# The output bias of layer three: from a matmul of ones to a GpSimd add on x

**Profile.** One profiled execution on the slowest core, in us unless ns is written; L12 is line 12 of the kernel. 1 busy time (PEld: TensorE's weight loads), 2 busy tenths in 40 slices (PEclk: granted clock), 3 DMA queues, 4 the chain that ended last, 5 costly groups with the idle time before them and its releaser, 6 DMA issues. The chain is left out here.

```text
span 1807.0 us, 27780 instructions
## 1 busy us (share of the span) xinstructions
PE 1569.9 (87%) x10876; PEld 821.8 (45%) x10876; DVE 659.9 (37%) x1555; ACT 508.9 (28%) x822; POOL 653.3 (36%) x527
## 2 busy tenths in 40 slices
PE   3323999999999999999999999999999587777774
PEld 2123454545454545454444444444444354444442
DVE  3751112121222221212112222222221478888886
ACT  1720111111111111111122222322222255555553
POOL 0201324242424242424333333243332255555553
PEclk9985999999999999999999999999999798998996
DMA  5463213132222223231010111001100311111100
GB/s 121 150 205 95 60 37 112 37 99 50 94 54 94 55 77 71 72 77 54 1 55 24 32 54 54 26 27 54 54 24 0 88 39 49 50 50 49 33 31 35
DMA packets 121820, 110.43 MB, mean 61 GB/s; under 512 B 53456, under 2 KB 89936, under 8 KB 121207
## 3 DMA queue, kind: packets, MB, share of 16 engines
q1 hardware_dynamic: 108487, 104.88, 19.7%
q10 hardware_dynamic: 13232, 4.10, 1.1%
HBM read 72.17 MB, written 35.34 MB: 59 GB/s over the span
## 5 line engine op out<-in xcount | busy, mean ns | idle before, releaser
L1034 POOL TENSOR_TENSOR hidden_low<-hidden,hidden_high 128x512 f16<-128x512 f32 (+1 forms) x216 | 257.0, 1190 | 761.1 <-DVE hidden_high L1095 451.3
L983 ACT ACTIVATE hidden<-hidden_bank,b 128x512 f32<-128x512 f32 x128 | 88.1, 688 | 632.3 <-PE hidden_bank L1134 632.3
L1095 DVE CAST hidden_high<-hidden 128x512 f16<-128x512 f32 x128 | 67.6, 528 | 435.4 <-ACT hidden L983 435.4
L1132 PE MATMUL hidden_bank<-condT_high,w_high 128*128 128x512 f16 x512 | 194.9, 381 | 8.2 <-DMA oct_down<-down_rows 8.1
L1133 PE MATMUL hidden_bank<-condT_low,w_high 128*128 128x512 f16 x512 | 195.0, 381 | 0.0
L1134 PE MATMUL hidden_bank<-condT_high,w_low 128*128 128x512 f16 x512 | 194.9, 381 | 0.0
L1132 PE MATMUL out_bank<-w_high,hidden_high 128*128 128x512 f16 x512 | 194.0, 379 | 0.0
L1133 PE MATMUL out_bank<-w_low,hidden_high 128*128 128x512 f16 x512 | 194.0, 379 | 0.0
L1134 PE MATMUL out_bank<-w_high,hidden_low 128*128 128x512 f16 x512 | 194.0, 379 | 0.0
L1108 DVE SCALAR_TENSOR_TENSOR hidden<-hidden_bank,oct_scales,b_rows 128x512 f32<-128x512 f32 (+1 forms) x88 | 66.0, 751 | 292.2 <-PE hidden_bank L1201 286.9
L1201 PE MATMUL hidden_bank<-condT_high,oct_gate 128*128 128x512 f16 (+1 forms) x352 | 133.7, 380 | 2.5 <-ACT b_rows L993 2.5
(11 more groups left out here) (284 smaller groups left out, 2707.1 us busy)
## 6 DMA issues: line engine op xcount, KB each, us to landing
x_between<-x SPq DMA_DIRECT2D x16, 1024.0 KB, 4.3
x<-in_x SPq DMA_DIRECT2D x8, 1024.0 KB, 5.4
x<-x_between SPq DMA_DIRECT2D x8, 1024.0 KB, 5.2
t_x<-x_between SPq DMA_DIRECT2D x32, 256.0 KB, 2.7
out<-t_y SPq DMA_DIRECT2D x32, 256.0 KB, 2.0
x_padded_high<-x_high SPq DMA_DIRECT2D x8, 520.0 KB, 3.2
x_padded_low<-x_low SPq DMA_DIRECT2D x8, 520.0 KB, 4.3
x_shifted_high<-x_padded_high SPq DMA_DIRECT2D x32, 130.0 KB, 2.5
```

Of the source, the lines that this page charges most:

```text
L983: nc.scalar.activation(h32[:, f % 2, :], hid_bank[f % 2][:, :], ACT.Gelu_apprx_tanh, bias=h.b1[:, f:f + 1], scale=1.0 / WS).then_inc(s_act ...
L1034: nc.gpsimd.tensor_tensor(hid[1][0:r, f % 3, :], h32[0:r, f % 2, :], hid[0][0:r, f % 3, :], ALU.subtract).then_inc(lows, 1)
L1095: nc.vector.tensor_copy(hid[0][:, f % 3, :], h32[:, f % 2, :]).then_inc(s_hh0, 1)
L1132: nc.tensor.matmul(out_ap, left[0], right[0], start=start and n == 0, stop=False)
```

**Old kernel.**

- time, median of 3 runs: 1805.44 us (1802.77 to 1806.99)
- span of the profiled execution, its own time: 1807.0 us
- PE / DVE / ACT / POOL busy in the span: 87% / 37% / 28% / 36%
- tail, from about 1408 us on: some 400 us
- 1600 to 1700 us: PE / DVE / ACT / POOL busy: 79.39 / 86.47 / 58.01 / 55.44 us of 100
- granted TensorE clock, 1600 to 1700 us: 0.90

**Reference program.**

```python
base_out = jnp.einsum('btd,od->bto', x, base_W) + base_b     # base_b: 512 values
logits = jnp.einsum('btd,nd->btn', x, router_W) + router_b
probs = jax.nn.softmax(logits, axis=-1)
...
h = jnp.einsum('btd,erd->bter', x, A)
lora = jnp.einsum('bter,eor->bto', h * w[..., None], B) * SCALING
return base_out + lora
...
x = x + _L2_ffn_ref(_L2_cond_ref(x, ...), ...)               # third layer
x = x + _L3_ffn_ref(_L3_cond_ref(x, ...), ...)               # fourth: int8-style quantized SwiGLU
```

**Modification.** The bias rows become float32 and are loaded unscaled into all partitions. The matmul of ones and what prepared its rows go. GpSimd adds the bias in place to the four tiles of x of group k + 1, two at the end of slot 2 of body k and two at the end of slot 3, after that tile's low half has been split off; `sums` waits for it. Group 0 is done ahead of the loop.

```diff
-    h.base_rows = sb("base_bias_rows", [P, D], F16)
+    h.base_rows = sb("base_bias_rows", [P, D], F32)
...
-            (base_b[:, :], a["L2_ffn_base_b"].partition_broadcast(P)),
+            (h.base_rows[:, :], a["L2_ffn_base_b"].partition_broadcast(P)),
...
-            link(nc.gpsimd.memset(h.base_rows[:, :], 0.0))
...
-            dve.wait_ge(s_q, 3)
-            nc.vector.tensor_scalar(h.base_rows[0:1, :], base_b[0:1, :], WS, None, ALU.mult)
-            link(nc.vector.tensor_scalar(base_high[32:33, :], base_b[32:33, :], WS, None, ALU.mult))
-            nc.vector.scalar_tensor_tensor(out=h.base_rows[32:33, :], in0=base_b[32:33, :], scalar=WS,
-                                           in1=base_high[32:33, :], op0=ALU.mult, op1=ALU.subtract)
...
+            def biased(g, p, u):
+                pool.wait_ge(s_xl, 2 * g + u + 1)
+                for t in (2 * u, 2 * u + 1):
+                    nc.gpsimd.tensor_tensor(x[:, p, t, :], x[:, p, t, :], h.base_rows[:, :], ALU.add).then_inc(s_xb, 1)
+
...
                     if t == 2 and has2:
                         y_split(k, p, 1)
-
+                    if t > 1 and hasc:
+                        biased(k + 1, 1 - p, t - 2)
+
+            for u in range(2):
+                biased(0, 0, u)
             over_bodies(pool, body)
...
                 dve.wait_ge(s_omm, GT * k + t + 1)
+                dve.wait_ge(s_xb, GT * k + t + 1)
...
-                        nc.tensor.matmul(out_bank[t % 2][:, :], ones[:, :], h.base_rows[:, :], start=True, stop=False)
                     passes(out_bank[t % 2][:, :], [(rows(t)[kc], [w[:, kc, 0:D] for w in h.base]) for kc in kcs],
-                           start=False, stop=False)
+                           start=kcs[0] == 0, stop=False)
```

More of the change, by code:

```diff
@@ L208, in prepare @@
         parts2 = [sb(f"mixed_bias2_{s}", [P, C], F16) for s in ("high", "low")]
-        base_b = sb("base_b_rows", [P, D], F32)
-        base_high = above[:, 0:D // 2].bitcast(F16)
         cw, cwT = sb("cw", [C, P], F32), sb("cwT", [P, C], F32)
@@ L1302, in tail_layers @@
         smalls = [b[:, 0:2 * SM].rearrange("p (t e) -> p t e", t=2) for b in (small_bank, c2_bank)]
-        s_zero = sem("t_zero")
+        s_zero, s_xb = sem("t_zero"), sem("t_xb")
         s_clear = sem("t_clear")
```

**Predicted.** A ring of DVE, ACT, POOL and PE steps was taken to bound layers three and four; 0.4 + 1 + 0.9 = 2.3 us per group, 14 us in six groups, less 1 us, gave about 1819; predicted 1818 us, 1806 to 1830.

**Effect.** Slower: a run takes 0.62% more time than it did.

| | before | after |
|---|---|---|
| median | 1806.22 us (1802.77 to 1807.33, 4 runs) | 1815.62 us (1814.84 to 1818.60, 4 runs) |
| ratio | | 1.0062, 95% interval 1.0048 to 1.0076 |
| profiled execution: own time, span | | 1815.35 us, 1813.5 us |

The change made the kernel slower by 9.4 us in the medians, which is a ratio of 1.0052; the ratio of the table is an estimate of its own, with its interval. First the page of the kernel after: span, and busy time of each engine.

A forecast was written before the change was run, and what follows sets the result against it.

The forecast's parts named there:

- The removed matmuls are off the path: Layers three and four: nothing waits on the 32 removed matmuls of ones, 12.6 us busy at most; gain about 1 us.
- the credit: About 1 us gained from the removed matmuls, in the first group, before the pipeline is full.
- The pair of slot 2 costs 0.4 us a group: Two GpSimd adds at the end of slot 2 fall mostly into idle POOL time; charged 0.4 us.
- The pair of slot 3 delays the products into `x_gate_up`: Adds at the end of slot 3 move POOL's products by 1.8 us; abs_max, with under 0.9 us slack, loses about 1 us.
- `q_scale` waits for the whole of the later `x_low`: DVE's q_scale, stretched while POOL works, waits for all of POOL's later subtraction into x_low: about 0.9 us more.
- Sum: 2.3 us in each of six groups, less 1 us: 1818 us: 0.4 + 1 + 0.9 = 2.3 us per group, 14 us in six full groups, less 1 us: about 1819; predicted 1818.
- Matrix throughput bounds nothing here: In pipelined layers three and four, neither matrix throughput nor memory is the bound; the ring of waiting steps is.
- The strongest way to the other side: Adds sink into POOL's idle time, DVE collisions get no worse, half the matmuls' 12.6 us counts: 1799 us; faster given 0.1.
- the ring: Four tile slots per group in layers three and four: DVE, ACT, POOL and PE steps, each waiting for the one before.

The follow-up runs named there:

- the four variants: Before plus adds of zeros, 1814.03 us; changed kernel without adds, 1803.13 us; with all four adds in slot 1, 1810.81 us; with only slot 3's pair moved there, 1806.22 us.

**Why the prediction held, and which terms were off.**

The cause of the slowdown is the pair of GpSimd adds at the end of slot 3, just ahead of GpSimd's two products into `x_gate_up`: VectorE's `abs_max`, which needs the products, comes 1.06 us later in each full group, and `q_scale` behind it takes 0.74 us longer. With that pair alone moved to slot 1, the kernel took 1806.22 us, beside 1804.15 us for the kernel before (ratio 1.0012); with it in place 1815.62 us, beside 1806.22 us (1.0062). Slots are measured below from the start of one `q_scale`, VectorE's scale of the layer four tile, to that of the next, and groups from one `spread`, a VectorE product that each group has once, to the next.

- *The removed matmuls are off the path; 1 us at most, in the first group.* Right in size. Without matmuls and without adds (the bias left out) the kernel took 1803.13 us against 1804.15 us, and with both in it 1814.03 us. The first of these is a ratio of 0.9990, whose interval, 0.9981 to 1.0000, reaches up to no gain. The place is half right: without adds the first group, from the `spread` of body 0 to that of body 1, took 26.43 us in one trace against 28.55 us before, but in the changed kernel 28.74 us, so that there the adds took the credit back.
- *The pair of slot 2 costs 0.4 us a group, as POOL has idle time there.* Measured 0.30 us, from slot 2 to slot 3 (10.66 to 10.96 us); `abs_max`, VectorE's reduction of `x_gate_up`, waits 0.20 us for POOL there, where it waited for nothing.
- *The pair of slot 3 delays the products into `x_gate_up`, and `abs_max` by about 1 us.* Measured 1.06 us from slot 3 to slot 0 (8.91 to 9.97 us). On this way DVE and POOL come late together. On DVE `inter_smooth` met an add and took 1.38 us in place of 0.43, of which 0.23 us came back in `logit_exp` (0.87 to 0.64 us); then `abs_max` still waited 0.28 us for the products. The prediction had the wait carry the 1 us and hid the stretch behind it, and the rows fit that: the products ended 4.93 us behind GpSimd's add into y (1629.80 to 1634.73), where `abs_max` had begun 3.89 us behind it before (1626.98 to 1630.87), so that by estimate the wait would have been 1.04 us with nothing stretched. No run separates the two; the pair's move took both away.
- *`q_scale` waits for the whole of the later `x_low`, 0.9 us more.* Measured 0.74 us: 1.20 to 1.94 us. It began at 1636.02 and ended at 1637.96; GpSimd's `x_low`, begun at 1635.80, ended at 1637.93. The Trainium skill, "SBUF — State Buffer", section "Who interferes with whom", says that a DVE instruction in a 2-port mode and a GpSimd one share a port pair, and that whoever issues first keeps it to the end while the other fully blocks. The trace agrees, to 0.03 us, if `q_scale` runs in such a mode, which no row here shows.
- *Sum: 2.3 us in each of six groups, less 1 us: 1818 us.* Measured 1815.62 us; this step was over-sized. The terms give 0.30 + 1.06 + 0.75 = 2.11 us a group, but only five groups paid all of it. In body 7 no x is left to split, so `q_scale` had nothing to meet and took 0.17 us; that period grew by 1.40 us. And from slot 1 to slot 2 the period gave back 0.20 us, with the matmuls kept just as without (11.45 and 11.48 us against 11.68). From the first `spread` to the eighth the traces differ by 311.47 - 300.28 = 11.19 us, and what comes behind it, the drain of the pipeline, was 1.3 us shorter in the changed kernel's trace.
- *Matrix throughput bounds nothing here.* Not so from slot 1 to slot 2. There TensorE was busy nearly throughout, and the time went with the granted clock. Two such stretches of the kernel before (us; busy and count of PE, weight loads, DVE, ACT, POOL; granted clock; DMA share; GB/s):

```profile
1509.58:1521.78 12.20, 11.86 (x77) 6.95 (x76) 9.22 (x19) 6.82 (x12) 5.40 (x5) 0.81 0.18 66
1601.33:1612.56 11.23, 10.54 (x77) 6.50 (x76) 9.08 (x18) 6.76 (x12) 5.42 (x5) 0.93 0.22 70
```

  In the changed kernel it was 11.34 us at a clock of 0.92 and 11.54 us at 0.90. So the 0.20 us given back are most likely the clock's, and so is a part at least of the shorter drain: its first stretch took 8.87 us at 0.83, and 10.17 us at 0.79 before, with TensorE busy all through it. The matmuls of ones did not count even here: without matmuls and adds the stretch took 11.92 us at a clock of 0.83, and 11.95 us at 0.83 before.

The strongest way to the other side, half of the matmuls' 12.6 us in the ring, was refuted by the 1.0 us that removing them is worth without the adds.

One trap lies in comparing the spans of the two traces, 1807.0 us before and 1813.5 us after, which differ by only 6.5 us. In that one execution of the kernel before, the first `spread` came 3.4 us later, most likely from a chance delay in the weight preparation (last section). The stretch from `spread` to `spread` is free of it, and the medians rest on several executions.

**What to carry to other kernels.**

Work that nothing waits for is worth little when it is taken away, here 1.0 us for 12.6 us of busy matmul. Work given to an engine with idle time is not free, as it delays what stands behind it in order and, here, stretched VectorE operations that ran beside it. Before moving an operation to GpSimd, find the gap in its timeline, what is next in its list and who waits for that, and which VectorE operations run in the gap; then look at the first and last bodies of the pipeline too, where the gap may not exist (all four adds of a body, put into a gap of 6.2 us, lost 5 us in one unfilled body).

**What the runs showed of the hardware that was not expected.**

- How long a stretched VectorE operation took did not follow its size: `q_scale`, two values a partition, took 0.17 us with GpSimd idle, and 1.94 us when it began 0.2 us after a GpSimd operation of 2.13 us. `inter_scale`, with one value a partition, took 0.15 us even with an add running, and `abs_max`, a reduction of 1024 values a partition, took 1.20 to 1.22 us throughout the tail.
- Which of the two engines pays can differ from one execution to another. In the weight preparation of the traced execution of the kernel before, a GpSimd subtraction began in the midst of 32 short VectorE operations, and one of these took 4.10 us, the median of them 0.19 us (timeline of DVE, then of POOL):

```profile
97.20 7.62 DVE L602 TENSOR_SCALAR oct_gate<-ternT 64x170 f16<-64x170 f16 x32
```

```profile
100.36 4.06 POOL L525 TENSOR_TENSOR w_low<-stage,w_high 128x2048 f16<-128x2048 f32 x1 [16.00 <-ACT w_high L413]
```

In the kernel after, it began near the end of the 32, none of which took over 0.21 us. VectorE then went on with a subtraction of its own, and GpSimd's took 6.47 us:

```profile
97.24 3.73 DVE L583 TENSOR_SCALAR oct_gate<-ternT 64x170 f16<-64x170 f16 x32
100.87 2.29 DVE L521 SCALAR_TENSOR_TENSOR w_low<-stage,w_high 128x2048 f16<-128x2048 f32 x1
```

```profile
100.64 6.47 POOL L506 TENSOR_TENSOR w_low<-stage,w_high 128x2048 f16<-128x2048 f32 x1 [16.64 <-ACT w_high L395]
```

The 32 operations of `oct_gate` took 3.70 to 3.73 us in the traces of the kernel after and of the four variants, that of the kernel with the preparation unchanged and the adds put in among them. So it was most likely chance, and not the change, that made it 3.9 us longer in this one, where the first `spread` of the tail came 3.4 us later than after the change; that the one caused the other was not tested.
